# The last layer of a convolution and attention hybrid, worked in units of 1,024 tokens

### What does this kernel compute?

```python
    def _L1_ffn_ref(x, W1, b1, W2, b2):
        import jax, jax.numpy as jnp
        import numpy as np
        ...
            scale = jnp.exp2((e - man_bits).astype(x.dtype))
            q = jnp.round(x / scale) * scale
            max_val = jnp.asarray((2.0 - 2.0 ** (-man_bits)) * 2.0 ** bias, x.dtype)
            q = jnp.where(jnp.abs(q) > max_val, jnp.sign(q) * jnp.inf, q)
            return jnp.where(x == 0, jnp.zeros_like(x), q)
        EXP_MUL, MAN_MUL = (5, 2)
        EXP_ACC, MAN_ACC = (5, 10)
        q_mul = lambda x: _float_quantize(x, EXP_MUL, MAN_MUL)
        q_acc = lambda x: _float_quantize(x, EXP_ACC, MAN_ACC)
        def _qlinear(x, W, b):
            y = q_acc(jnp.einsum('bsk,nk->bsn', q_mul(x), q_mul(W)))
            return q_acc(y + q_mul(b))
        h = jax.nn.relu(_qlinear(x, W1, b1))
        y = _qlinear(h, W2, b2)
        return y
    ...
    def _ln_t(v, eps=1e-5):
        m = jnp.mean(v, axis=-1, keepdims=True)
        s = jnp.var(v, axis=-1, keepdims=True)
        return (v - m) / jnp.sqrt(s + eps)
    ...
    # --- layer 0 (conv_attn_hybrid) ---
    x = x + _L0_conv_ref(_gn(x), L0_conv_W1, L0_conv_b1, L0_conv_W2, L0_conv_b2, L0_conv_coef)
    # --- layer 1 (conv_attn_hybrid) ---
    t = _to_tokens(x)
    t = t + _L1_attn_ref(_ln_t(t), L1_attn_w1, L1_attn_bn1_gamma, L1_attn_bn1_beta, L1_attn_bn1_mean, L1_attn_bn1_var, L1_attn_r, L1_attn_i, L1_attn_rb, L1_attn_ib, L1_attn_w2, L1_attn_bn2_gamma, L1_attn_bn2_beta, L1_attn_bn2_mean, L1_attn_bn2_var)
    t = t + _L1_ffn_ref(_ln_t(t), L1_ffn_W1, L1_ffn_b1, L1_ffn_W2, L1_ffn_b2)
    x = _from_tokens(t, x)
    return x
```

### Which lines change?

Both images of a unit are handled by one instruction where the tiles allow it: the first bias and ReLU (1,024 columns, in place in `y1`), the 8-bit casts on VectorE (2,048 columns) and ScalarE (1,024 columns), the eviction of the transposed tokens (1,024 columns), the second bias and the residual (768 columns). The moments are computed for two units (16 columns) at a time. The multiplications and the evictions of `pm` and `pn` stay at 512 tokens. Every engine has a new order, in which `back` runs 8 units ahead (4 before), the normalisation 3 ahead, and the second half of the layer one to two units behind. `z1` is dropped. The waits were rewritten to match. The core of the diff follows; the lines it replaces in `step` and in the helpers stand in the kernel above.

```diff
-    NS = 2 * UNITS
+    TWO = UNITS // 2
     STATS = 2 * TR_W
     LN_STEPS = 3
+    BACK, NORM = 8, 3
...
-        xq = sb("xq", [C, 2, TOK], F8)
-        y1 = sb("y1", [128, 2, HM, TOK], F16)
-        z1 = sb("z1", [128, 2, HM, TOK], F16)
-        h = sb("h", [128, 2, HM, TOK], F8)
-        y2 = sb("y2", [128, 2, TR_W, C], F16)
-        z2 = sb("z2", [128, 2, TR_W, C], F16)
+        xq = sb("xq", [C, 2, 2, TOK], F8)
+        y1 = sb("y1", [128, 2, HM, 2, TOK], F16)
+        h = sb("h", [128, 2, HM, 2, TOK], F8)
+        y2 = sb("y2", [128, 2, 2 * TR_W, C], F16)
+        z2 = sb("z2", [128, 2, 2 * TR_W, C], F16)
...
+        def everywhere(step):
+            def body(engine):
+                for n in range(2):
+                    step(0, n, True)
+                with engine.Fori(0, PAIRS // U - 1) as q:
+                    for n in range(2, UNITS + 2):
+                        step(q, n, True)
+                for n in range(2, UNITS + 2):
+                    step(PAIRS // U - 1, n, False)
+            return body
+        def there(n, more):
+            return n >= 0 and (n < UNITS or more)
...
+            def residual(q, n):
+                pool.wait_ge(z2_ready, UNITS * q + n + 3)
+                u, part, j = place(n)
+                at = tn[:, u, part, j, :, :].rearrange("p b (w c) -> p (b w) c", c=C)
+                nc.gpsimd.tensor_tensor(at, at, z2[:, n % 2, :, :], ALU.add).then_inc(out_ready, 1)
+            def step(q, n, more):
+                if n > 1:
+                    residual(q, n - 2)
+                if n % 2 and there(n + 5, more):
+                    root(q, (n + 5) // 2)
...
+            def step(q, n, more):
+                if there(n, more):
+                    widen(q, n, 1)
+                if n and there(n - 1, more):
+                    narrow(q, n - 1, 0)
+                if there(n + 2, more):
+                    transpose(q, n + 2)
+                if there(n + 1, more):
+                    widen(q, n + 1, 0)
+                if n and there(n - 1, more):
+                    narrow(q, n - 1, 1)
+                if there(n + BACK, more):
+                    back(q, n + BACK)
+            for n in range(5):
                 back(0, n)
             pe.wait_ge(fold, 6)
             transpose(0, 0)
+            for n in range(5, 7):
+                back(0, n)
+            widen(0, 0, 0)
+            transpose(0, 1)
+            back(0, 7)
+            everywhere(step)(pe)
...
+            def accumulate1(q, n, b):
+                if b == 0 and n > 1:
+                    act.wait_ge(h_ready, UNITS * q + n - 1)
+                    act.wait_ge(h_last, UNITS * q + n - 1)
+                act.wait_ge(m_full, 2 * (UNITS * q + n) + b + 1)
                 act.sem_inc(begun, 1)
+                nc.scalar.activation(y1[:, n % 2, :, b, :], pm[:, :, :], ACT.Copy).then_inc(m_free, 1)
+            def last_chunk(q, n):
+                act.wait_ge(z1_ready, UNITS * q + n + 1)
+                act.sem_inc(begun, 1)
+                nc.scalar.activation(h[:, n % 2, HM - 1, :, :], y1[:, n % 2, HM - 1, :, :], ACT.Copy, saturate=False)\
                     .then_inc(h_last, 1)
...
+            def step(q, n, more):
+                if there(n, more):
+                    accumulate1(q, n, 0)
+                if n > 1 and there(n - 2, more):
+                    accumulate2(q, n - 2, 1)
+                if n and there(n - 1, more):
+                    last_chunk(q, n - 1)
+                if there(n + 1, more):
+                    keep_tokens(q, n + 1)
+                if there(n, more):
+                    accumulate1(q, n, 1)
+                if n and there(n - 1, more):
+                    accumulate2(q, n - 1, 0)
+                if there(n + BACK - 1, more):
+                    keep_back(q, n + BACK - 1)
+            for n in range(5):
                 keep_back(0, n)
             keep_tokens(0, 0)
+            for n in range(5, 7):
+                keep_back(0, n)
+            everywhere(step)(act)
...
+            def bias1(q, n):
+                dve.wait_ge(m_free, 2 * (UNITS * q + n) + 3)
+                dve.sem_inc(begun, 1)
                 for m in range(HM):
+                    last = nc.vector.tensor_scalar(y1[:, n % 2, m, :, :], y1[:, n % 2, m, :, :], b1q[:, m:m + 1], 0.0,
+                                                   ALU.add, ALU.max)
+                last.then_inc(z1_ready, 1)
+            def quantise(q, n):
+                if n > 1:
+                    dve.wait_ge(n_full, 2 * (UNITS * q + n) - 2)
+                dve.wait_ge(z1_ready, UNITS * q + n + 1)
                 dve.sem_inc(begun, 1)
+                nc.vector.tensor_copy(h[:, n % 2, 0:HM - 1, :, :], y1[:, n % 2, 0:HM - 1, :, :], saturate=False)\
                     .then_inc(h_ready, 1)
+            def bias2(q, n):
+                dve.wait_ge(out_ready, UNITS * q + n + 1)
+                dve.wait_ge(n_free, 2 * (UNITS * q + n) + 3)
+                dve.sem_inc(begun, 1)
+                nc.vector.tensor_tensor(z2[:, n % 2, :, :], y2[:, n % 2, :, :],
+                                        b2q[:, :].unsqueeze(1).to_broadcast([128, 2 * TR_W, C]), ALU.add)\
                     .then_inc(z2_ready, 1)
+            def step(q, n, more):
+                ready = n % 2 and there(n + 5, more)
+                if there(n, more):
+                    bias1(q, n)
+                    quantise(q, n)
+                if n > 1 and there(n - 2, more):
+                    bias2(q, n - 2)
+                if there(n + NORM, more):
+                    for b in range(2):
+                        normalise(q, n + NORM, b)
+                for stage in range(LN_STEPS):
+                    if ready:
+                        moments(q, (n + 5) // 2, stage)
+                    if stage < 2 and there(n + BACK - 1, more):
+                        stats(q, n + BACK - 1, stage)
+            dve.sem_inc(z2_ready, 2)
...
+            for n in range(7):
                 for b in range(2):
                     stats(0, n, b)
+                if n % 2:
+                    for stage in range(LN_STEPS):
+                        moments(0, n // 2, stage)
+                if n in (2, 3, 6):
                     for b in range(2):
+                        normalise(0, {2: 0, 3: 1, 6: 2}[n], b)
+            everywhere(step)(dve)
```

More of the change, by code:

```diff
@@ L1597, in finish @@
         tn = sb("tn", [128, U, PARTS, 2, 2, TR])
[L1598 to L1607, removed]
-        xh = sb("xh", [128, 2, 2, TR])
-        xq = sb("xq", [C, 2, TOK], F8)
-        y1 = sb("y1", [128, 2, HM, TOK], F16)
-        z1 = sb("z1", [128, 2, HM, TOK], F16)
-        h = sb("h", [128, 2, HM, TOK], F8)
-        y2 = sb("y2", [128, 2, TR_W, C], F16)
-        z2 = sb("z2", [128, 2, TR_W, C], F16)
+        st = sb("st", [128, 2, 2 * STATS, 2, 3])
+        total = sb("total", [128, 2 * STATS])
+        apart = sb("apart", [128, 2 * STATS])
+        inner = sb("inner", [128, 2 * STATS])
+        between = sb("between", [128, 2 * STATS])
+        within = sb("within", [128, 2 * STATS])
+        var = sb("var", [128, 2, 2 * STATS])
+        power = sb("power", [128, 2 * STATS])
+        mean = sb("mean", [128, 2, 2 * STATS])
+        rstd = sb("rstd", [128, 2, 2 * STATS])
+        xh = sb("xh", [128, 2, 2, TR])
+        xq = sb("xq", [C, 2, 2, TOK], F8)
[3 more added lines that the diff above has]
+        z2 = sb("z2", [128, 2, 2 * TR_W, C], F16)
         po = pb("po", [128, 2, 512])
@@ L1676, in store @@
             def store(q, u, part):
-                sp.wait_ge(out_ready, NS * q + 4 * (PARTS * u + part) + 6)
+                sp.wait_ge(out_ready, UNITS * q + 2 * (PARTS * u + part) + 4)
                 sp.sem_inc(begun, 1)
@@ L1709, in _ @@
             nc.gpsimd.memset(power[:, :], -0.5).then_inc(set_up, 1)
-            pool.sem_inc(out_ready, 2)
             for u in range(U):
@@ L1713, in _, with root @@
                     pool.sem_inc(out_stored[u][part], 64)
+            pool.sem_inc(out_ready, 2)
             pool.wait_ge(set_up, 1)
[L1717 to L1744, removed]
+            def root(q, k):
+                pool.wait_ge(ln_step, LN_STEPS * (TWO * q + k + 1))
+                nc.gpsimd.tensor_tensor(rstd[:, k % 2, :], var[:, k % 2, :], power[:, :], ALU.pow).then_inc(rooted, 1)
+            def residual(q, n):
[8 more added lines that the diff above has]
+                    root(q, (n + 5) // 2)
+            for k in range(3):
+                root(0, k)
+            everywhere(step)(pool)
         @block.tensor
@@ L1766, in back, with transpose, widen, narrow @@
                 last.then_inc(o_full, 1)
[L1768 to L1776, removed]
+            def transpose(q, n):
+                for b in range(2):
+                    pe.wait_ge(x_ready, 2 * (UNITS * q + n) + b + 1)
+                    if b == 0:
+                        pe.wait_ge(t_free, UNITS * q + n + 1)
+                    pe.sem_inc(begun, 1)
+                    for j in range(TR_W):
```

(104 more changed lines are left out.)

20 lines of the change are left out of this document (removed).

### What does the profiler show before the change?

One profiled execution on the slowest core, in us unless ns is written; L12 is line 12 of the kernel. 1 busy time (PEld: TensorE's weight loads), 2 busy tenths in 40 slices (PEclk: granted clock), 3 DMA queues, 4 the chain that ended last, 5 costly groups with the idle time before them and its releaser, 6 DMA issues. The chain is left out here.

```text
span 3426.3 us, 107665 instructions
## 1 busy us (share of the span) xinstructions
PE 3113.8 (91%) x39480; PEld 2487.9 (73%) x39480; DVE 2164.6 (63%) x6071; ACT 1984.4 (58%) x3233; POOL 1240.2 (36%) x1789
## 2 busy tenths in 40 slices
PE   6999999999999999999999789996999998677776
PEld 5888888888888888888888566664888888233333
DVE  3645646546556456455455376674767676799998
ACT  3555555555555555555455255564666666688887
POOL 4524424424334334244233165552000000355555
PEclk9999999999999999999999889998999999899999
DMA  2434544455265255344433586666756562967652
GB/s 85 69 60 92 82 79 94 62 92 103 46 113 87 56 94 87 69 91 72 81 65 61 99 280 200 194 173 152 175 136 154 135 156 74 235 159 167 146 126 63
DMA packets 369597, 390.75 MB, mean 114 GB/s; under 512 B 193607, under 2 KB 333995, under 8 KB 368811
## 3 DMA queue, kind: packets, MB, share of 16 engines
q1 hardware_dynamic: 369066, 383.77, 52.2%
HBM read 220.09 MB, written 163.58 MB: 112 GB/s over the span
## 5 line engine op out<-in xcount | busy, mean ns | idle before, releaser
L631 ACT ACTIVATE c_lin<-c_ph,c_coef 128x384 f32<-128x384 f32 x1152 | 719.1, 669 | 616.8 <-PE c_ph L486 613.3
L730 DVE TENSOR_TENSOR c_s<-c_lin,c_ph 128x384 f32<-128x384 f32 x1152 | 638.4, 554 | 521.4 <-ACT c_lin L631 515.5
L500 PE MATMUL c_pv<-c_w,c_s 128*64 128x96 f32 x13824 | 659.6, 250 | 0.0
L500 PEld LDWEIGHTS c_pv<-c_w,c_s 128*64 128x64 f32 x13824 | 587.4, 137 | 96.6 <-issue 96.6
L397 POOL CAST c_x_hi<-c_xn 96x384 fp32r<-96x384 f32 x384 | 192.6, 502 | 1119.6 <-ACT c_xn L623 1115.8
L481 PE MATMUL c_ph<-c_x_hi,c_w_hi 97*128 97x384 f32 x1152 | 430.0, 373 | 9.0 <-issue 7.5
L623 ACT ACTIVATE c_xn<-c_px,c_shift,c_rstd 96x384 f32<-96x384 f32 x384 | 254.2, 662 | 274.4 <-PE c_px L469 272.7
L399 POOL TENSOR_TENSOR c_x_lo<-c_xn,c_x_hi 96x384 fp32r<-96x384 f32 x384 | 385.6, 1004 | 30.8
L486 PE MATMUL c_ph<-c_x_lo,c_w_hi 97*128 97x384 f32 x1152 | 391.6, 340 | 0.7 <-issue 0.4
L482 PE MATMUL c_ph<-c_x_hi,c_w_lo 97*128 97x384 f32 x1152 | 389.0, 338 | 0.0
L481 PEld LDWEIGHTS c_ph<-c_x_hi,c_w_hi 97*128 97x128 f32 x1152 | 217.3, 189 | 145.3 <-issue 120.5
(11 more groups left out here) (143 smaller groups left out, 5407.2 us busy)
## 6 DMA issues: line engine op xcount, KB each, us to landing
rows<-r_seg SPq DMA_DIRECT2D x256, 192.0 KB, 2.9
zt<-c_u SPq DMA_DIRECT2D x384, 96.0 KB, 2.4
c_z<-zt SPq DMA_DIRECT2D x96, 384.0 KB, 6.7
m_a<-rows SPq DMA_DIRECT2D x96, 288.0 KB, 5.1
c_xl<-in_x SPq DMA_DIRECT2D x32, 768.0 KB, 5.3
c_res<-in_x SPq DMA_DIRECT2D x96, 256.0 KB, 4.2
t<-c_res SPq DMA_DIRECT2D x96, 256.0 KB, 3.1
r_t<-t SPq DMA_DIRECT2D x32, 768.0 KB, 5.2
```

The source lines that it names most:

```text
L500: last = nc.tensor.matmul(pv[SIDE * half:SIDE * (half + 1), i % 2, C * j:C * (j + 1)], s[:, i % 2, m, at:at + SIDE], w2[:, m, :], start=(m ...
L631: nc.scalar.activation(lin[:, m, :], ph[:, m, 0:BN], ACT.Identity, bias=coef[:, m, 1:2], scale=coef[:, m, 2:3]).then_inc(lin_ready, 1)
L730: nc.vector.tensor_tensor(s[:, i % 2, m, :], lin[:, m, :], ph[:, m, 0:BN], ALU.mult).then_inc(h_free, 1)
```

### How long did it take before?

| | before |
|---|---|
| time, median of 3 runs | 3418.55 us (3411.22 to 3424.55) |
| time of the profiled execution | 3428.48 us |
| its span | 3426.3 us |
| instructions | 107665 |
| TensorE matmul busy (PE) | 3113.8 us, 91% |
| VectorE busy (DVE) | 2164.6 us, 63% |
| ScalarE busy (ACT) | 1984.4 us, 58% |
| GpSimd busy (POOL) | 1240.2 us, 36% |

### What happened to the run time?

The kernel now needs 1.2% more time.

The changed kernel takes 3457.1 us (median of 4 runs, 3455.21 to 3463.54) where the kernel before takes 3416.67 us: a ratio of 1.0121, 95% interval 1.0104 to 1.0138. It is slower by 40 us. The forecast was 26 us faster.

A forecast was written before the change was run, and what follows sets the result against it. VectorE was taken to bound the last stage; units falling from 7.25 to 6.7 us save 0.55 us over 64 units, 35 us, less 8 to 10 us at start and end: net 26 us, so 3392 us, range 3368 to 3420.

The forecast's parts named there:

- VectorE bounds the stage: Last stage: VectorE is busy 99.26 of 100 us and sets the pace, 7.25 us per unit of 1,024 tokens.
- VectorE saves fixed cost: Last stage, per unit: wider first biases save 420 ns, casts and second biases 70 ns each, paired moments 300 ns.
- Net 0.7 us: 6.55 us per unit: VectorE in the last stage: the savings less about 150 ns for the cast waiting on its bias, leaving 6.55 us.
- ScalarE nearly level: Last stage: ScalarE saves about 0.4 us per unit, leaving 6.0 to 6.7 us, so 6.7 us per unit is expected.
- The stall at the turn of the loop stays: Last stage, where the loop turns: the TensorE stall of 3 to 4 us is unchanged.
- 8 to 10 us lost at the start and the end: Last stage: more back transforms ahead, VectorE idling in the last eight units and a whole-unit drain cost 8 to 10 us.
- The strongest way to the other side: Last stage: single-buffered pm and pn chain TensorE, ScalarE, VectorE at 7.5 us per unit, 3435 us; slower overall had chance 0.11.

### Why was the prediction wrong?

The main cause of the 40 us: the new order releases GpSimd's residual, 1.65 us long, right ahead of the eight normalise instructions, and one normalise per unit then stands still until the residual has ended, 1,652 ns in the median instead of 318. Over 59 of the 64 units that is 79 us on the engine that sets the pace. With the residual cut to 8 of 768 columns, and nothing else changed, the kernel took 3381.87 us, 75 us less than the changed kernel and 35 to 39 us less than the kernel before. With nothing but VectorE's old order put back (normalisation, second bias, cast) it took 3416.58 us, the time of the kernel before.

The other orders bear this out. In each trace, the time held is what VectorE instructions issued during the residual last beyond the median of their kind; the time lost is the kernel's time less the 3381.87 us:

| what the changed kernel has altered | held | lost |
|---|---|---|
| nothing | 79 us | 75 us |
| the residual as two instructions of 384 columns | 73 us | 65 us |
| the second bias behind the normalisation | 52 us | 53 us |
| VectorE's old order | 44 us | 35 us |
| the second bias behind the normalisation, the moments behind the statistics | 23 us | 37 us |

The two agree within 10 us in all but the last. There VectorE is also idle 3 us more of 100 than with the residual cut (92.8 us busy instead of 95.8, from 3000 to 3300 us), as the moments wait for one another; over the stage that is an estimated 14 us. Nor is it a conflict over one tile: a held moments instruction touches only the statistics, and the statistics instruction, which reads the tile that the residual works on (`f_tn`), is not held.

Point by point:

- *VectorE bounds the stage, at 7.25 us per unit of 1,024 tokens.* Right: the starts in the trace before are 7.27 us apart.
- *VectorE saves fixed cost: first bias at a pitch of 400 ns, casts and second biases 70 ns each, fewer moments, down to 6.55 us per unit.* Right in size. Three first biases take 1.26 us and one 473 ns, a pitch of 0.39 us, the cast stands 0.13 us behind the bias that it waits for (forecast 0.15 us), and with the residual cut the units are 6.22 and 6.81 us, 6.52 us in the mean.
- **The step that failed** is that same sum taken as the whole: "Net 0.7 us: 6.55 us per unit". It let every VectorE instruction that the diff left alone, the normalisation among them, keep the length that it had in the trace before. Those lengths hold only beside the instructions that ran at the same time. Before, the cast followed the second bias, was issued ahead of the residual and made GpSimd wait (the residual took 1,293 ns, 907 at the least, and nobody needed it soon), and then the statistics ran beside it. After, the normalisation follows the second bias. The term of 1.33 us per unit that is missing from the sum (1,652 less 318 ns) is larger than the 0.7 us that the sum saved.
- *ScalarE nearly level, so 6.7 us per unit.* Too careful: with the residual cut ScalarE is busy 90 to 93 of 100 us and the units are 6.52 us long.
- *The stall at the turn of the loop stays.* It stayed, somewhat smaller. Before, the two units at the first turn were together 5.0 us longer than two of 7.27 us; after, the long unit is 3.4 us over its 8.14 us.
- *8 to 10 us lost at the start and the end.* The right mechanism, sized too small: the first first-bias comes 27.3 us after the first eviction of `po` instead of 15.8 us, and from the first bias of the last unit to the end it is 15.3 us instead of 13.3 us, 13.5 us in all.
- *The strongest way to the other side is the chain through the single buffers of `pm` and `pn`, 7.5 us per unit, 3435 us.* That price counts 0.25 us on 64 units and leaves out the 8 to 10 us at the start and the end, with which it would be about 3444 us. The direction happened, by another cause. With the residual cut and all buffers and TensorE's order as they are, the units were 6.52 us; TensorE's granted clock was 0.97 there, 0.84 to 0.86 with the standstill, so the slower clock followed from the standstill. ScalarE's 108.9 us of waiting for `pm` is the same delay seen further down.

The Trainium skill has the rule that was missing, on the page "SBUF — State Buffer", section "Who interferes with whom": VectorE has one pair of SBUF ports to itself and shares a second pair with GpSimd; whoever issues first has the shared pair for the whole instruction, and the other fully blocks. It names `tensor_scalar` and `cast` as instructions that can use both pairs, where their operands allow it, and says that a `tensor_tensor` with both inputs in SBUF contends with GpSimd's reads; the order of issue decides who is held. This case's traces agree for the residual in both directions: a normalise is held until 64 to 71 ns past its end, a moments `tensor_tensor` takes 1.65 us instead of 0.18 us, and a residual behind a cast takes 2,552 ns instead of 1,649. The rule could have been seen at work in the trace before, in the residual of 1,293 ns whose shortest is 907.

Why the cures were partial: every order tried only hands the standstill on. With the second bias behind the normalisation the kernel took 3434.54 us, since the third moments instruction was held 1.47 us in every second unit. With the moments also behind the statistics it took 3419.11 us: the statistics are not held, but they last 1.36 us against 1.64 us of residual, and the moments in a row wait for one another. What the widening itself is worth in this kernel, 35 to 39 us, was seen only with the residual nearly left out. The kernel before was not run without its residual; in its trace the residual holds VectorE for 3 us at most in all, so this should be close to the widening's own worth. An order that keeps it with the residual in place was not found here.

### What carries over to other kernels?

When a change reorders an engine, take the lengths of the instructions it did not touch as open: ask for each long GpSimd instruction which VectorE instruction is issued right behind its release, before and after. In the trace the sign is a group whose mean grew while its median did not, with long members that end with an instruction of the other engine; an instruction longer than its own shortest is the same sign on the side that waits. If GpSimd must work beside a bound VectorE, give it a VectorE instruction that is not held (here the statistics), or one that is issued first, so that GpSimd waits (the cast, in the kernel before). Then ask what is issued behind that one: with the cast of 2,048 columns ahead of it, the residual outlasted the cast and held the first moments instruction 1.48 us in every second unit.

### What did the runs show of the hardware that was not expected?

- The statistics instruction (BATCH_NORM_STATS2) is never held: in the kernel before, the residual ran during 120 us of its 127 us, and none was over 267 ns.
- GpSimd's other long instruction, the power of 16 columns, holds nobody: it ran from 3111.74 for 3.09 us beside three first biases (1.26 us together) and the cast of 2,048 columns (1.23 us), which had the same lengths where it was absent (1.25 and 1.23 us); over the whole trace none of the 56 first biases issued during it took more than 487 ns. The page named above gives the shared ports to whoever issued first for the whole instruction; for this one the measurement differs, and the measurement decides. The power is itself longer behind a running first bias: 3,075 to 3,092 ns in the 23 of 32 cases that start with about 320 ns of a first bias left, 3,194 to 3,197 ns in the three with about 430 ns left, 2,901 ns at the least. Why it holds nobody was not tried; that it reads and writes only 16 columns, against 768 of the residual, is a guess.
- An instruction of 16 columns and 0.18 us can stand for 1.65 us. The cost of meeting the residual is what is left of the residual, whatever the size of the one that meets it.
